# Four graph layers on eight cores: the context product of the last two layers in three rounded passes instead of one full-precision product

## The chip, the cores and the metric

The kernel runs on all 8 cores of one Trainium2 chip. Each core has its own eighth of the graphs and all of the weights, and the cores exchange nothing. The metric is device time in microseconds, that of the slowest core; the median over the runs is compared. Profiles show one execution on the slowest core.

## The reference

128 graphs of 64 tokens with 384 features pass through four groups of layers, each with a residual and a layer norm after it: a directed graph convolution of two layers, a graph attention, a second attention with an adjacency mask, and a relational group of two layers. The change is in the relational group, whose layer is:

```python
for l in range(L):                                    # L = 2
    m_left  = einsum('bsh,oh->bso', h, W_left[l])
    m_right = einsum('bsh,oh->bso', h, W_right[l])
    u_left  = einsum('bih,bjh->bij', h, m_left) / temper
    u_right = einsum('bih,bjh->bij', h, m_right) / temper
    u = u_left * adj_tri + u_left * diag_mask + u_right * swapaxes(adj_tri, 1, 2)
    delta_exp_u = exp(u) * adj
    attention = delta_exp_u / (sum(delta_exp_u, axis=2, keepdims=True) + 1e-10)
    h_lin = einsum('bsh,oh->bso', h, W_lin[l]) + b_lin[l]
    ctx = matmul(attention, h_lin)
    h = relu(_layer_norm(ctx, ln_a[l], ln_b[l]))
```

The division by the row sum is left to the layer norm after the context.

## The kernel before

A core has 16 graphs, taken as 8 pairs of two graphs, that is 128 token rows. Six passes of 8 pairs make 48 items: the code's n, 0 to 47, with `n // PAIRS` the layer (`DIGCN` 0 and 1, `ATTN` 2 and 3, `REL` 4 and 5, so n 32 to 47). Each engine has its program written out: `over_steps` walks over steps, and in every step calls the bodies of the three stages, a later stage beginning while the one before ends. In a body, `item(k)` is the pair that entered the stage k steps ago; the calls in a body, in their order, are the order on that engine's queue. Engines wait for each other by counting semaphores (`Count`, `upto(n)`).

A product with weights is made in three rounded passes (`three`, L512): both factors are kept as a rounded part (`_hi`, type fp32r) and a difference (`_lo`), and hi by hi, hi by lo and lo by hi are added up in one PSUM bank.

A step of the relational stage, for the pair n = item(4), with the value product one pair ahead (item(3)):

- TensorE: `product` (L796, 12 products with 64 columns of weights), `feature_major` (27 passes of 256 columns, L512), `transpose_delta` (L570), `transpose_x` of a later pair (while there is one), `value` of the next pair (9 passes of 384 columns into `LIN_BANK`), `context` (L595, one full-precision product, which the trace shows as two records).
- VectorE: `take_logits` (L1418, reading PSUM, and L1424, reading SBUF twice), `mask` (L1121 and L1122, with the row sum read out after it; it frees `transpose_delta`), `scale_and_offset` (L1174) of an earlier pair, `guard`, in the last layer `residual` and the statistics of z, `take_lo` (L1091, while there is an input transpose), `take_context` (L1154 statistics, L1160, L1165 centring), `take_weights` (L1099, w_lo: one or two parts a step after the contexts of n 32 to 37).
- ScalarE: the exponential (L901), the copy of the m product (L1055), `take_delta_t` (L1040: two copies of 64x64 that keep the two diagonal blocks of the transposed delta), `take_hi` (L844, L849), the copy of the value product into `lin_values` (L1067), `finish` (L884 or L888), `take_weights` (L861, a whole matrix at once, in three of the steps).
- POOL: two products that make the next pair's mask (L1677, L1680), `ctx_scale` and `z_scale` (operations on single columns), `add_bias` (L1665) on `lin_values`, 128x384.

For the first pairs of the stage the input transpose, `take_hi` and `take_lo` stand in the body of the attention stage, ahead of the relational body; POOL's addition of the residual after the second attention (L1656) stands there too.

## Time and profile before

| | |
|---|---|
| median of 3 runs | 381.61 us (381.54 to 382.33) |
| profiled execution | 380.75 us |
| its span, from the first to the last instruction | 379.0 us (cores: 378.1 to 379.0) |
| mean granted TensorE clock | 0.983 to 0.987 on the eight cores |
| TensorE busy | 358.0 us (94%), 3206 matmuls |
| VectorE, ScalarE, POOL busy | 266.3 (70%), 210.2 (55%), 214.6 us (57%) |
| chain that ended last | 88% TensorE, 3% VectorE, 2% POOL, 2% DMA |

The profiled execution's own time is the span and what lies around it. Busy times are of one core; a matmul's record is longer than its share of the engine, since matmuls follow each other in a pipeline, so what one costs is read from the distance of starts.

### The profile page before, as it was taken

What the parts mean: (1) busy time and instruction counts of PE and PEld (TensorE: products, weight loads), DVE (VectorE), ACT (ScalarE), POOL (GpSimd) and SP (SyncE); (2) the same over time, 40 slices, a digit from 0 to 9 for tenths busy, and PEclk for the clock granted to TensorE, in tenths of its full rate; (3) what the DMA queues carried; (4) which work ended last, traced back from release to release, by engine and by line L of the source; (5) the groups of instructions that cost most, each with busy time, mean ns of one, the idle gap of its engine ahead of it and who ended that gap; (6) DMA issues with size and microseconds to landing.
All of it is one profiled execution on the core that took longest, in us unless ns stands there. A gap on an engine that the chain in (4) does not pass through costs nothing.

```text
span 379.0 us, 9366 instructions; the slowest of 8 cores (378.1 to 379.0 us)
## 1 busy us (share of the span) xinstructions
PE 358.0 (94%) x3206; PEld 318.9 (84%) x3206; DVE 266.3 (70%) x738; ACT 210.2 (55%) x464; POOL 214.6 (57%) x413
## 2 busy tenths in 40 slices
PE   8898999999999989999999999999899999999960
PEld 5777898989889989999999989988798998989830
DVE  3558889989997777888776787555565655467584
ACT  4755686766754555654666764755546454453422
POOL 7055545465866533444455667776374645567775
PEclk9999999999999999999999999999999999999985
DMA  7971424202303122113121301523230000001102
GB/s 200 218 245 18 103 65 109 88 6 48 69 5 73 34 45 83 35 40 88 31 81 26 88 25 36 142 58 73 49 92 17 10 15 7 15 10 49 37 22 83
DMA packets 21119, 24.04 MB, mean 63 GB/s; under 512 B 11344, under 2 KB 18000, under 8 KB 21072
## 3 DMA queue, kind: packets, MB, share of 16 engines
q1 hardware_dynamic: 21072, 23.44, 24.3%
q8 instruction: 26, 0.43, 0.5%
q14 instruction: 21, 0.17, 0.2%
HBM read 18.62 MB, written 1.57 MB: 53 GB/s over the span
## 4 chain that ended last, share of the span: by engine, by line
PE 88%; DVE 3%; POOL 2%; DMA 2%; issue 2%; ACT 1%; SPq 1%; POOLq 0%; DVEq 0%; ACTq 0%
PE bank L512 62%; PE bank L546 4%; PE bank L706 3%; PE bank L591 3%; PE bank L723 3%; PE bank L796 3%; PE bank L595 3%; PE bank L678 3%; DMA w_raw<-in_weights 2%; PE bank L607 1%; PE bank L570 1%; PE bank L739 1%; POOL zln L1535 1%; POOL ln L1570 0%; ACT attn_work L960 0%
## 5 line engine op out<-in xcount | busy, mean ns | idle before, releaser
L512 PE MATMUL bank<-w_hi,xt_hi 128*128 128x384 f32 x240 | 86.8, 362 | 0.6 <-DVE w_lo L1106 0.5
L512 PE MATMUL bank<-xt_hi,w_hi 128*128 128x256 f32 x288 | 83.0, 288 | 0.0
L512 PE MATMUL bank<-w_hi,xt_lo 128*128 128x384 f32 x240 | 80.7, 336 | 0.0
L512 PE MATMUL bank<-w_lo,xt_hi 128*128 128x384 f32 x240 | 80.6, 336 | 0.0
L512 PE MATMUL bank<-xt_lo,w_hi 128*128 128x256 f32 x288 | 79.9, 277 | 0.0
L512 PE MATMUL bank<-xt_hi,w_lo 128*128 128x256 f32 x288 | 79.8, 277 | 0.0
L512 PEld LDWEIGHTS bank<-xt_hi,w_hi 128*128 128x128 f32 x288 | 54.1, 188 | 3.3 <-issue 3.1
L1578 POOL TENSOR_TENSOR attn_work<-attn_work,vec 128x384 f32<-128x384 f32 x32 | 33.0, 1053 | 41.9 <-ACT attn_work L912 41.9
L512 PEld LDWEIGHTS bank<-xt_lo,w_hi 128*128 128x128 f32 x288 | 54.1, 188 | 0.0
L512 PEld LDWEIGHTS bank<-xt_hi,w_lo 128*128 128x128 f32 x288 | 54.1, 188 | 0.0
L1091 DVE TENSOR_TENSOR xt_lo<-bank,xt_hi 128x384 fp32r<-128x384 f32 x48 | 26.6, 553 | 36.3 <-ACT whole_inputs L849 25.1
L512 PEld LDWEIGHTS bank<-w_hi,xt_hi 128*128 128x128 f32 x240 | 45.3, 189 | 4.3 <-issue 1.7
L512 PEld LDWEIGHTS bank<-w_lo,xt_hi 128*128 128x128 f32 x240 | 45.4, 189 | 0.0
L512 PEld LDWEIGHTS bank<-w_hi,xt_lo 128*128 128x128 f32 x240 | 45.1, 188 | 0.0
L1631 POOL TENSOR_TENSOR attn_work<-attn_work,top 128x384 f32<-128x384 f32 x32 | 26.6, 831 | 20.2 <-DVE top L1339 18.1
L912 ACT ACTIVATE attn_work<-bank 64x384 f32<-64x384 f32 x64 | 31.1, 486 | 10.9 <-PE bank L512 8.6
L969 ACT ACTIVATE attn_work<-attn_work 128x384 f32<-128x384 f32 x32 | 16.8, 525 | 30.5 <-POOL attn_work L1631 30.5
L844 ACT ACTIVATE xt_hi<-bank 128x384 fp32r<-128x384 f32 x48 | 23.6, 494 | 17.9 <-PE bank L546 15.1
L1665 POOL TENSOR_TENSOR graph_work<-graph_work,vec 128x384 f32<-128x384 f32 x16 | 16.0, 1002 | 29.7 <-ACT graph_work L1067 29.3
L1532 POOL TENSOR_SCALAR zln<-zmv 128x1 f32<-128x1 f32 x32 | 7.9, 247 | 40.4 <-DVE zmv L1194 39.3
L884 ACT ACTIVATE normed<-z,zln 128x384 f32<-128x384 f32 x31 | 22.0, 709 | 11.8 <-POOL zln L1538 11.7
L1099 DVE TENSOR_TENSOR w_lo<-w_raw,w_hi 128x384 fp32r<-128x384 f32 x48 | 28.1, 607 | 0.0
(138 smaller groups left out, 771.1 us busy)
## 6 DMA issues: line engine op xcount, KB each, us to landing
w_raw<-in_weights SPq DMA_DIRECT2D x18, 576.0 KB, 5.2
v_in<-v_kept_tile SPq DMA_DIRECT2D x64, 49.5 KB, 2.0
vec<-in_vectors SPq DMA_DIRECT2D x6, 288.0 KB, 4.9
normed<-in_x SPq DMA_DIRECT2D x8, 192.0 KB, 8.7
edges<-in_adj SPq DMA_DIRECT2D x48, 32.0 KB, 1.7
out<-normed SPq DMA_DIRECT2D x8, 192.0 KB, 1.9
vec<-in_vectors SPq DMA_DIRECT2D x2, 480.0 KB, 6.6
vec<-in_vectors SPq DMA_DIRECT2D x4, 192.0 KB, 5.9
```

The costliest lines, as they stand in the source:

```text
L512: last = nc.tensor.matmul(outp, l(c), r(c), start=(c == 0 and k == 0), stop=(c == C - 1 and k == 2))
L546: last = nc.tensor.transpose(turned(n)[:, c * P:(c + 1) * P], source(n)[:, c * P:(c + 1) * P], ident[:, :])
L591: last = nc.tensor.matmul(bank[halves[g], ctx_bank(n), 0:D], delta2[:, b, halves[g]], values[:, b, g * D:(g + 1) * D], start=True, stop=True)
L844: nc.scalar.activation(xt_hi[:, n % 4].rearrange("p c i -> p (c i)"), turned(n), ACT.Copy).then_inc(xt_hi_ready.sem, 1)
L884: nc.scalar.activation(target(n), z_of(n), ACT.Identity, bias=zln[:, n % 2, 2:3], scale=zln[:, n % 2, 1:2]).then_inc(fin_ready.sem, 1)
L912: last = nc.scalar.activation(values[to, n % 2, g * D:(g + 1) * D], bank[halves[g], side_bank(n, m), 0:D], ACT.Copy)
L969: nc.scalar.activation(probs[:, 2 * first:2 * end], shifted[:, 2 * first:2 * end], ACT.Exp, scale=SCALE[n // PAIRS]).then_inc(probs_ready[ ...
L1091: nc.vector.tensor_tensor(xt_lo[:, n % 4].rearrange("p c i -> p (c i)"), turned(n), xt_hi[:, n % 4].rearrange("p c i -> p (c i)").bitcast( ...
L1099: nc.vector.tensor_tensor(w_lo[:, w, c], w_raw[:, m % RAW, c], w_hi[:, w, c].bitcast(fp32), ALU.subtract).then_inc(weights_lo, 1)
L1578: nc.gpsimd.tensor_tensor(both, both, vec[:, n // PAIRS % 2, g], ALU.add).then_inc(sides_kept[g].sem, 1)
L1631: nc.gpsimd.tensor_tensor(shifted[:, slots], scores[:, slots], top[:, n % 2, slots].unsqueeze(2).broadcast_to([P, count, N]), ALU.subtract ...
L1665: nc.gpsimd.tensor_tensor(lin_values[:, n % 2], lin_values[:, n % 2], vec[:, n // PAIRS % 2, 0], ALU.add).then_inc(lin_kept.sem, 1)
```

## The change

The context of the pairs n 32 to 45 (`in_parts`; the last two pairs keep the old product) is made of three passes of rounded factors. Its left factor, the transposed delta, is split into `delta_t_hi` (ScalarE rounds it while it copies it out of PSUM, in place of the plain copy) and `delta_t_lo` (VectorE, the difference, two blocks of 64x64). Its right factor, the value product with its bias, is now added by VectorE straight out of PSUM (`sum_lin`, in place of ScalarE's copy and POOL's `add_bias`), rounded by ScalarE at the head of the next step (`take_lin_hi`) and subtracted by POOL, also in the next step and ahead of the mask products (`take_lin_lo`). `lin_parts` lies in the tile `inputs`, which the first attention used. The parts of delta outside the two blocks are set to zero once, at the start of POOL's queue.

```diff
@@ -98,6 +98,8 @@
 
 
         graph_work = sb("graph_work", [P, 21 * P])
+        delta_t_hi = sb("delta_t_hi", [P, 2, P], fp32r)
+        delta_t_lo = sb("delta_t_lo", [P, 2, P], fp32r)
 
         def work(first, *shape):
             flat = graph_work[:, first:first + int(np.prod(shape))]
@@ -157,6 +159,7 @@
         heads = sb("heads", [P, D])
 
 
+        lin_parts = inputs[:, :, :, :].rearrange("p (b k) c i -> p b k (c i)", b=2)
         ht_hi, ht_lo = inputs[:, 0:2], inputs[:, 2:4]
 
         bank = ctx.enter_context(nc.psum_tensor("bank", [P, 8, 512], fp32))
@@ -348,6 +362,10 @@
         def stage_of(n):
             return n // RUN
 
+        def in_parts(n):
+
+            return n // PAIRS in REL and n < LAST - 1
+
         def next_input(s, item):
 
             return item(0) if s < RUN else RUN + s
@@ -554,7 +572,7 @@
                 elif n == 2:
                     pe.wait_ge(*(value_raw[m] if m < 2 else own_kept).upto(0))
                 elif value_ready[m].has(n - 1):
-                    read = value_raw[m] if m < 2 else own_kept
+                    read = lin_summed if in_parts(n - 1) else lin_raw if n == LAST else value_raw[m] if m < 2 else own_kept
                     pe.wait_ge(*read.upto(n - 1))
                 elif v_kept.has(n - 1):
                     pe.wait_ge(*v_kept.upto(n - 1))
@@ -590,6 +608,12 @@
                     for g in range(2):
                         last = nc.tensor.matmul(bank[halves[g], ctx_bank(n), 0:D], delta2[:, b, halves[g]],
                                                 values[:, b, g * D:(g + 1) * D], start=True, stop=True)
+                elif in_parts(n):
+                    pe.wait_ge(*lin_lo_ready.upto(n))
+                    lin_hi, lin_lo = lin_parts[:, b, 0], lin_parts[:, b, 1]
+                    for k, (l, r) in enumerate(((delta_t_hi[:, b], lin_hi), (delta_t_hi[:, b], lin_lo),
+                                                (delta_t_lo[:, b], lin_hi))):
+                        last = nc.tensor.matmul(bank[:, CTX_BANK[2], 0:D], l, r, start=k == 0, stop=k == 2)
                 else:
                     pe.wait_ge(*lin_kept.upto(n))
                     last = nc.tensor.matmul(bank[:, CTX_BANK[2], 0:D], delta_t[:, b], lin_values[:, b],
@@ -1036,13 +1060,27 @@
                     act.wait_ge(*delta_t_ready.upto(n))
                     if ctx_ready.has(n - 2):
                         act.wait_ge(*ctx_ready.upto(n - 2))
+                    if n == 2 * RUN:
+                        act.wait_ge(lo_rows_set, 1)
+                    to, done = (delta_t_hi, delta_hi_ready) if in_parts(n) else (delta_t, delta_parts_ready)
                     for half in halves:
-                        done = nc.scalar.activation(delta_t[half, n % 2, half], bank[half, TURNED_BANK[2], half],
+                        last = nc.scalar.activation(to[half, n % 2, half], bank[half, TURNED_BANK[2], half],
                                                     ACT.Copy)
-                    done.then_inc(delta_parts_ready.sem, 1)
+                    last.then_inc(done.sem, 1)
+
+                def take_lin_hi(n):
+                    act.wait_ge(*lin_summed.upto(n))
+                    if n < 2 * RUN + 2:
+                        act.wait_ge(*proj_ready.upto(3 * PAIRS - 1))
+                    if ctx_ready.has(n - 2):
+                        act.wait_ge(*ctx_ready.upto(n - 2))
+                    nc.scalar.activation(lin_parts[:, n % 2, 0], lin_values[:, n % 2], ACT.Copy
+                                         ).then_inc(lin_hi_ready.sem, 1)
 
                 def body(s, item):
                     n = item(4)
+                    if n is not None and in_parts(n):
+                        take_lin_hi(n)
                     if n is not None and n != LAST:
                         exponentials(n)
                     if item(3) == LAST:
@@ -1060,12 +1098,12 @@
                     if own_input(s, item) is not None:
                         take_hi(item(0))
                     t = item(3)
-                    if t is not None:
+                    if t is not None and not in_parts(t):
                         act.wait_ge(*value_ready[0].upto(t))
                         if ctx_ready.has(t - 2):
                             act.wait_ge(*ctx_ready.upto(t - 2))
                         nc.scalar.activation(lin_values[:, t % 2], bank[:, LIN_BANK, 0:D], ACT.Copy
-                                             ).then_inc(value_raw[0].sem, 1)
+                                             ).then_inc(lin_raw.sem, 1)
                     if t == LAST:
                         take_delta_t(LAST)
                     if item(6) is not None:
@@ -1424,6 +1462,22 @@
                     nc.vector.tensor_tensor(logits[:, b, 0:N], masked_u[:, b, 0], masked_u[:, b, 1], ALU.add
                                             ).then_inc(logits_ready.sem, 1)
 
+                def take_delta_lo(n):
+                    dve.wait_ge(*delta_hi_ready.upto(n))
+                    dve.wait_ge(lo_rows_set, 1)
+                    for half in halves:
+                        last = nc.vector.tensor_tensor(
+                            delta_t_lo[half, n % 2, half], bank[half, TURNED_BANK[2], half],
+                            delta_t_hi[half, n % 2, half].bitcast(fp32), ALU.subtract)
+                    last.then_inc(delta_parts_ready.sem, 1)
+
+                def sum_lin(n):
+                    dve.wait_ge(*value_ready[0].upto(n))
+                    if lin_lo_ready.has(n - 2):
+                        dve.wait_ge(*lin_lo_ready.upto(n - 2))
+                    nc.vector.tensor_tensor(lin_values[:, n % 2], bank[:, LIN_BANK, 0:D], layer_vector(n, 0), ALU.add
+                                            ).then_inc(lin_summed.sem, 1)
+
                 def take_context(n):
                     ctx_statistics(n)
                     ctx_aggregate(n)
@@ -1453,8 +1507,12 @@
                     if norm:
                         z_statistics(ended)
                         z_aggregate(ended)
+                    if n is not None and in_parts(n):
+                        take_delta_lo(n)
                     if own_input(s, item) is not None:
                         take_lo(item(0))
+                    if item(3) is not None and in_parts(item(3)):
+                        sum_lin(item(3))
                     if n is not None and n < LAST - 1:
                         take_context(n)
                     take_weights(split_at(2, s))
@@ -1508,6 +1566,8 @@
             step(nc.gpsimd.memset(v_kept_tile[:, :, :, :, :], 1.0))
             nc.gpsimd.memset(biggest[:, :, :], 0.0).then_inc(v_tiles_set, 1)
             step(nc.gpsimd.memset(delta_t[:, :, :], 0.0))
+            step(nc.gpsimd.tensor_copy(delta_t_hi[:, :, :], delta_t[:, :, :]))
+            nc.gpsimd.tensor_copy(delta_t_lo[:, :, :], delta_t[:, :, :]).then_inc(lo_rows_set, 1)
             step(nc.gpsimd.memset(pair_rows[:, :], 0.0))
             for quarter in range(4):
                 rows = slice(quarter * HD, (quarter + 1) * HD)
@@ -1660,14 +1720,24 @@
                 return body
 
             def relational_steps():
+                def take_lin_lo(n):
+                    pool.wait_ge(*lin_hi_ready.upto(n))
+                    if ctx_ready.has(n - 2):
+                        pool.wait_ge(*ctx_ready.upto(n - 2))
+                    nc.gpsimd.tensor_tensor(lin_parts[:, n % 2, 1], lin_values[:, n % 2],
+                                            lin_parts[:, n % 2, 0].bitcast(fp32), ALU.subtract
+                                            ).then_inc(lin_lo_ready.sem, 1)
+
                 def add_bias(n):
-                    pool.wait_ge(*value_raw[0].upto(n))
+                    pool.wait_ge(*lin_raw.upto(n))
                     nc.gpsimd.tensor_tensor(lin_values[:, n % 2], lin_values[:, n % 2], vec[:, n // PAIRS % 2, 0],
                                             ALU.add).then_inc(lin_kept.sem, 1)
 
                 def body(s, item):
                     layer_begins(2, s - 3)
                     n = item(3)
+                    if item(4) is not None and in_parts(item(4)):
+                        take_lin_lo(item(4))
                     if n is not None:
                         b = n % 2
                         pool.wait_ge(*edges_loaded.upto(n))
@@ -1687,7 +1757,7 @@
                         ctx_scale(item(4))
                     if item(6) is not None and item(6) // PAIRS in NORMED:
                         z_scale(item(6))
-                    if n is not None and n != LAST:
+                    if n is not None and n != LAST and not in_parts(n):
                         add_bias(n)
                 return body
 
```

(Left out: the declarations of the new semaphores, and a counter, `LastTwo`, that serves the last two pairs.)

## Rows read from the trace of the kernel before

**Rows 1.** Windows, a step of the last two layers: length, busy per engine, clock, DMA.

```profile
297.67:304.40 6.73, 6.73 (x56) 6.01 (x55) 4.35 (x13) 4.13 (x10) 3.65 (x7) 1.00 0.03 6
```

**Rows 2.** Chain of waits near 268 us: start, us, what.

```profile
268.40 0.95 DVE graph_work L1424
```

**Rows 3.** Timeline, TensorE, near 19 and 292 us: start, us, instruction.

```profile
18.84 0.34 PE L512 MATMUL bank<-w_hi,xt_lo 128*128 128x384 f32 x1
19.10 0.57 PE L607 MATMUL bank<-graph_work 128*64 128x64 f32 x12
...
290.34 0.27 PE L570 MATMUL bank<-ident,graph_work 128*128 128x128 f32 x1
...
292.17 0.34 PE L512 MATMUL bank<-w_hi,xt_lo 128*128 128x384 f32 x1
292.34 0.81 PE L595 MATMUL bank<-graph_work 128*128 128x384 f32 x2
293.08 0.88 PE L796 MATMUL bank<-m_kept,whole_inputs 128*64 128x128 f32 x12
```

**Rows 4.** Timeline, ScalarE, steps of n = 35 and 36.

```profile
291.30 0.43 ACT L1040 ACTIVATE graph_work<-bank 64x64 f32<-64x64 f32 x2
...
299.27 0.49 ACT L1067 ACTIVATE graph_work<-bank 128x384 f32<-128x384 f32 x1
299.65 0.52 ACT L888 ACTIVATE hidden_or_k<-y_b 128x384 f32<-128x384 f32 x1
300.07 1.16 ACT L861 ACTIVATE w_hi<-w_raw 128x1152 fp32r<-128x1152 f32 x1
```

**Rows 5.** Timelines, POOL and TensorE, step of n = 32; in brackets idle before, and releaser.

```profile
268.25 1.01 POOL L1656 TENSOR_TENSOR z<-heads,normed 128x384 f32<-128x384 f32 x1 [2.58 <-DVE heads L1371]
...
270.21 0.33 PE L570 MATMUL bank<-ident,graph_work 128*128 128x128 f32 x1 [1.06 <-DVE dsum L1122]
```

**Rows 6.** Timeline, POOL, its first bias additions (four in one line).

```profile
19.70 3.94 POOL L1578 TENSOR_TENSOR attn_work<-attn_work,vec 128x384 f32<-128x384 f32 x4 [9.82 <-ACT attn_work L912]
```

**Rows 7.** Timeline, VectorE, from take_lo to the mask of n = 37.

```profile
299.39 0.56 DVE L1091 TENSOR_TENSOR xt_lo<-bank,xt_hi 128x384 fp32r<-128x384 f32 x1 [2.44 <-ACT whole_inputs L849]
299.91 0.57 DVE L1154 BATCH_NORM_STATS2 stats<-bank 128x6 f32<-128x384 f32 x1
...
301.26 1.16 DVE L1099 TENSOR_TENSOR w_lo<-w_raw,w_hi 128x384 fp32r<-128x384 f32 x2
...
303.49 0.08 DVE L1122 DVE_READ_ACCUMULATOR2_ANT dsum<- 128x1 f32 x1
```

**Rows 8.** Timelines, ScalarE, VectorE and TensorE, step of n = 34.

```profile
281.32 0.49 ACT L849 ACTIVATE whole_inputs<-bank 128x384 f32<-128x384 f32 x1
...
282.62 0.23 DVE L1424 TENSOR_TENSOR graph_work<-graph_work 128x64 f32<-128x64 f32 x1
...
283.46 0.08 DVE L1122 DVE_READ_ACCUMULATOR2_ANT dsum<- 128x1 f32 x1
...
283.94 0.27 PE L570 MATMUL bank<-ident,graph_work 128*128 128x128 f32 x1
```

**Rows 9.** Timeline, TensorE, step of n = 44.

```profile
350.88 0.27 PE L570 MATMUL bank<-ident,graph_work 128*128 128x128 f32 x1
...
352.56 0.81 PE L595 MATMUL bank<-graph_work 128*128 128x384 f32 x2
```

**Rows 10.** Timelines, VectorE and POOL, near 75 us (two POOL additions in one line).

```profile
75.55 0.99 DVE L1099 TENSOR_TENSOR w_lo<-w_raw,w_hi 128x384 fp32r<-128x384 f32 x1
...
75.11 2.31 POOL L1578 TENSOR_TENSOR attn_work<-attn_work,vec 128x384 f32<-128x384 f32 x2 [2.76 <-ACT attn_work L912]
```

**Rows 11.** Timelines, POOL, VectorE and TensorE, step of n = 33.

```profile
276.66 0.35 POOL L1677 TENSOR_TENSOR graph_work<-edges,triangle 128x64 f32<-128x64 f32 x1
...
276.74 0.34 DVE L1122 CUSTOM_DVE_ANT_0 graph_work<-graph_work,edges 128x64 f32<-128x64 f32 x1
...
277.15 0.33 PE L570 MATMUL bank<-ident,graph_work 128*128 128x128 f32 x1
```

More of the change, by code:

```diff
@@ L196, in upto @@
                 return self.sem, self.order.index(n) + 1
+        class LastTwo(Count):
+            def upto(self, n):
+                return self.sem, n - LAST + 2
         class Loads(Count):
@@ L243, in four_graph_layers @@
         value_ready = [Count(f"value_ready{m}", GRAPH if m == 0 else DIGCN) for m in range(3)]
-        value_raw = [Count(f"value_raw{m}", GRAPH if m == 0 else DIGCN) for m in range(2)]
+        value_raw = [Count(f"value_raw{m}", DIGCN) for m in range(2)]
         own_kept = Count("own_kept", DIGCN)
-        lin_kept = Count("lin_kept", REL)
+        lin_kept = LastTwo("lin_kept", REL)
+        lin_raw = LastTwo("lin_raw", REL)
+        lin_summed = Count("lin_summed", REL)
+        lin_hi_ready = Count("lin_hi_ready", REL)
+        lin_lo_ready = Count("lin_lo_ready", REL)
+        delta_hi_ready = Count("delta_hi_ready", REL)
+        lo_rows_set = semaphore("lo_rows_set")
         sides_kept = [Count(f"sides_kept{g}", DIGCN) for g in range(2)]
```

## The prediction, made before the changed kernel was run

> **What bounds the kernel now.** I read the windows by step first: over the last two layers a step with an input transpose takes 6.73 us, and TensorE is busy for all of it, VectorE for 4.35, ScalarE for 4.13, POOL for 3.65 [rows 1]. So every 0.1 us that goes from TensorE's step comes off the end, and every 0.1 us that TensorE has to wait is added. The other engines have room on the mean; what can hurt is the order on their queues, which I read from their timelines. Then the chain of waits: it runs over TensorE there, but near 268 us a VectorE addition of 64 columns, L1424, stands in it with 0.95 us [rows 2], and that line decides most of what follows. I call the pairs of the last two layers by the code's n, 32 to 47, and T(n) the transpose of delta (L570) that follows a pair's mask and precedes its context.
>
> **What it gives TensorE.** The last value matmul starts at 292.17, the full-precision context at 292.34, the product after it at 293.08: 0.74 us for the context [rows 3]. Rounded passes of the same 128x384 shape start 0.17 us apart (292.17 to 292.34) [rows 3]. The third pass will be followed by products with 64 columns of weights; where a rounded pass was followed by such a one, at 18.84, the next started 0.26 later [rows 3]. So the context becomes 0.17 + 0.17 + 0.26 = 0.60, or 0.61 with 0.173 a pass: 0.13 less. If the switch to narrow weights cost nothing any more, it would be 0.74 - 0.52 = 0.22. Fourteen contexts (n 32 to 45) change: 1.8 us, at most 3.1. I take 1.8, because the switch stays. The Trainium skill ("FP8 and Floating Point Precision", TensorE Precision Notes) counts four passes for a true FP32 product; by it one pass of 0.17 goes, 2.4 us in all, a little more than the rows give.
>
> **What it adds to the others.** ScalarE: the PSUM copy of 0.49 goes, and a rounding copy from SBUF, by the nearest row 0.52 (L888), comes at the head of the next step [rows 4]: a wash, but later. POOL: the bias add goes and a subtraction of the same 128x384 shape comes, about 1.0 each by L1656 [rows 5], but later in the step and ahead of the two mask products. The two copies at the start of POOL's queue fall into 9.82 us in which it waits for ScalarE before its first bias add [rows 6], so they cost nothing; without that cover they would delay the first contexts by their own length, under 1 us. VectorE: sum_lin, 0.52 by the spacing of the same shape at 299.39 and 299.91 [rows 7], in line before the statistics of the context, and two 64x64 differences before the context: between 0.23 (one L1424 [rows 8], the other hidden in its pipeline) and 0.46, and I take 0.37.
>
> **The difference of delta.** With an input transpose between T and the context there are 2.0 us (290.34 to 292.34 [rows 3]), and ScalarE's parts end 291.73, 1.39 after T [rows 4]; with 0.37 and 0.08 of signalling that is 1.84: hidden. For n 44 and 45 there is no such transpose: T at 350.88, the context at 352.56 [rows 9], 1.68 later. So 0.2 each, 0.4 in all (0 to 0.6).
>
> **The place of sum_lin.** Where take_lo stands between T and the next mask (n from 36 on), VectorE's line of take_lo, statistics, w_lo, logits and mask grows by 0.52, and the next T comes 0.13 earlier. For n = 37 the masked row sum is read out by 303.57 [rows 7], and T is two steps of 6.73 after 290.34 [rows 1, 3], at 303.80: a margin of 0.23 becomes -0.42, and TensorE waits that long. That step has two w_lo, 1.16 together [rows 7]. With one (n = 36) the margin is half a microsecond more and lasts within 0.1; with none (n 39 on) it is 1.3. For n 33 to 35 and 44, 45 VectorE is idle before the context, and sum_lin is hidden there.
>
> **The place of POOL's subtraction.** This is the large term. A VectorE operation with both inputs in SBUF and a POOL operation hold each other up: L1424 took 0.95 instead of 0.23 and ended at 269.35, as POOL's residual addition, 268.25 to 269.26, did [rows 2, 5, 8]. A w_lo begun at 75.55 took 0.99 inside two POOL additions, which took 2.31 instead of twice 1.0 [rows 10]: they take turns, whole operations at a time. The Trainium skill ("SBUF — State Buffer", Who interferes with whom) calls it an exclusive lock for the whole instruction; if the two shared the port instead, about half of the losses below would remain, and these rows agree with the lock. Until now POOL's addition ran under statistics and centring, which read PSUM. The subtraction waits for sum_lin and ScalarE, so it starts where VectorE's w_lo, logits and masks are:
> - n = 32: it queues behind the residual addition, 269.25 to 270.25, over the mask for which TensorE already waits 1.06 us [rows 5]. 0.45 to 0.75; I take 0.6.
> - n = 33: at 276.66 a mask product of POOL (0.35) got in between the halves of the mask; the second was done at 277.08, and T followed at 277.15, with no margin [rows 11]. Now 1.0 us stands in that place: 0.65 to 0.75; 0.7.
> - n = 34: ScalarE's plain copy ends at 281.81; rounding until 282.2, subtraction 282.3 to 283.3, over L1424 at 282.62. Held until 283.2, 0.6, and the masks then meet the mask products; the margin was 0.40 (283.54 to 283.94) [rows 8]. 0.2 to 0.55; 0.4.
> - n = 35: two w_lo again, with a margin like that of n = 37 before, and the subtraction gets its turn between them: 0.6 to 1.0; 0.7.
> - n = 37: finish moves up to 299.27, the weight copy to 299.69 to 300.85, rounding ends at 301.3, subtraction 301.35 to 302.35 [rows 4]. VectorE comes to its two w_lo at 301.26 + 0.52 = 301.78 [rows 7], waits 0.5, and gives a turn to a mask product between them, 0.15. With the 0.42 above: 1.0 (0.8 to 1.1).
> - n 36 and 38 come after a late T, when ScalarE's copy of the m product is already done, so that take_lo starts some 0.6 earlier after T: 0.15 together (0 to 0.5).
> - n 39 to 45: L1424 is held by 0.2, and of the 1.3 some 0.6 is left: nothing.
>
> Sum: 0.6 + 0.7 + 0.4 + 0.7 + 1.0 + 0.15, and 0.4 for n 44 and 45: 3.95 lost, 1.8 gained, +2.1. With the ends 2.7 to 5.25 are lost: +0.9 to +3.4. The profiled execution took 380.75, its span 379.0 and 1.75 around it, and is 0.86 under the median of the runs shown, 381.61. So 382.85 for that execution and 383.7 for the median.
>
> **Rivals.**
> (a) The subtraction does not meet VectorE: it reaches POOL early enough, or runs under work that reads PSUM, as the bias add did. Then 0.42 (n = 37), 0.15 (n = 34, the difference of delta) and 0.4 remain: 1.0 lost against 1.8 gained, 380.8; and 379.5 if a context saves 0.22. For it: the collisions hang on tenths of a microsecond. Against: L1424 in the chain, and that the subtraction waits for sum_lin, behind which VectorE's other operations follow at once. It decides if the collisions cost under 0.8 us in all.
> (b) About half of them happen: some 2 us lost against 1.8, 381.8, within 0.7 of no change.
> (c) The passes save nothing, because each costs 0.04 more where its operands were just written or the mode changes; the losses stay: 381.6 + 3.95 = 385.6. Against: the value product's nine passes start 0.17 apart.
> That the last two layers do not set the end is excluded by the 6.73 of 6.73.
>
> **Chances.** Forecast 0.5, (a) 0.25, (b) 0.17, (c) 0.08. A measurement of this kernel tells about 0.2%, 0.76 us, from no change. Faster by more than that: 0.2, most of (a). Within it: 0.24, made of (b), 0.05 of (a) and 0.02 of the forecast's edge. Slower: 0.56. The range, 380.6 to 385.2, takes in the forecast's own 382.5 to 385.0, all of (b) and the nearer half of (a); the far part of (a) and most of (c), 0.2, are left out.
>
> **What would show it.** In the profile after: 0.61 from the last value matmul's successor to the product, for n 32 to 45; waits of TensorE at T for VectorE's masked sum of 0.4 to 1.0 at n = 32, 33, 34, 35 and 37, and none from 39 to 43, whose steps are 6.60 us; the subtraction at 1 us with a w_lo, a logits sum or a mask stretched over it; waits of the context for the difference of delta at n 44 and 45 alone, of 0.2. I am wrong if the waits at T are missing, if others as long stand elsewhere, or if the steps from 39 to 43 did not shrink.

## The result and the profile after

The changed kernel took 384.74 us (median), the kernel before, run beside it, 382.18: a ratio of 1.0069, 95% interval 1.0053 to 1.0085, some 2.6 us slower. The profiled execution took 383.96, its span is 382.2 against 379.0. The forecast was 2.1 us slower.

The page of the profile after, busy time of each engine and shares of the chain that ended last:

```profile
PE 358.1 (94%) x3220; PEld 321.2 (84%) x3220; DVE 281.7 (74%) x780; ACT 211.9 (55%) x464; POOL 216.5 (57%) x415
...
PE 81%; DVE 6%; issue 4%; POOL 3%; ACT 2%; DMA 2%; SPq 0%; POOLq 0%; ACTq 0%; DVEq 0%
```

TensorE is busy for 358.1 us, 358.0 before, in a longer span: its share of the chain fell from 88% to 81%, and the engines that it waits for have more of it. VectorE has 15 us more.

I read the change from one stretch, from T(32) to T(47), since the start of a core differs between executions of any kernel by up to 4 us (the transpose of n = 1 began between 14.5 and 18.4 us on the cores of these traces). Windows of that stretch: first the kernel before, then the one after (length, busy of PE, PEld, DVE, ACT, POOL, granted clock, DMA):

```profile
270.21:364.39 94.18, 93.64 (x744) 82.93 (x745) 55.89 (x180) 45.59 (x113) 56.12 (x114) 1.00 0.12 32
```

```profile
271.54:367.49 95.95, 93.63 (x759) 85.27 (x759) 71.47 (x221) 47.24 (x112) 56.81 (x115) 1.00 0.13 32
```

1.77 us longer, all of it time in which TensorE is not busy (2.32 against 0.54), and T(32) itself waits 0.43 longer [rows 5]. With the 0.36 that was lost near the start (below) that makes the 2.6. Timeline of TensorE, after, the transposes of n = 32, 33, 34, 35 and 37, with the idle time before each and its releaser:

```profile
271.54 0.33 PE L588 MATMUL bank<-ident,graph_work 128*128 128x128 f32 x1 [1.49 <-DVE dsum L1160]
...
279.06 0.33 PE L588 MATMUL bank<-ident,graph_work 128*128 128x128 f32 x1 [0.70 <-DVE dsum L1160]
...
286.08 0.33 PE L588 MATMUL bank<-ident,graph_work 128*128 128x128 f32 x1 [0.21 <-DVE dsum L1160]
...
292.52 0.27 PE L588 MATMUL bank<-ident,graph_work 128*128 128x128 f32 x1
...
306.65 0.33 PE L588 MATMUL bank<-ident,graph_work 128*128 128x128 f32 x1 [0.67 <-DVE dsum L1160]
```

What made them wait is seen at POOL's subtraction (L1727) and VectorE's line beside it; timelines, after, n = 33, 34, 35 and 37:

```profile
277.88 1.04 POOL L1727 TENSOR_TENSOR inputs<-graph_work,inputs 128x384 fp32r<-128x384 f32 x1
...
277.95 1.04 DVE L1160 CUSTOM_DVE_ANT_0 graph_work<-graph_work,edges 128x64 f32<-128x64 f32 x1
...
284.08 1.03 POOL L1727 TENSOR_TENSOR inputs<-graph_work,inputs 128x384 fp32r<-128x384 f32 x1 [2.62 <-ACT inputs L1077]
...
284.10 0.28 DVE L1456 TENSOR_TENSOR graph_work<-bank,graph_work 128x128 f32<-128x128 f32 x1
284.41 0.77 DVE L1462 TENSOR_TENSOR graph_work<-graph_work 128x64 f32<-128x64 f32 x1
...
289.20 1.01 POOL L1727 TENSOR_TENSOR inputs<-graph_work,inputs 128x384 fp32r<-128x384 f32 x1 [1.20 <-ACT inputs L1077]
...
289.88 1.34 DVE L1137 TENSOR_TENSOR w_lo<-w_raw,w_hi 128x384 fp32r<-128x384 f32 x2
...
303.41 1.02 POOL L1727 TENSOR_TENSOR inputs<-graph_work,inputs 128x384 fp32r<-128x384 f32 x1 [2.88 <-ACT inputs L1077]
...
303.77 1.67 DVE L1137 TENSOR_TENSOR w_lo<-w_raw,w_hi 128x384 fp32r<-128x384 f32 x2
```

A mask product of 64 columns that took 0.34 in [rows 11] takes 1.04 and ends just behind POOL's subtraction (278.99 and 278.92); the addition of [rows 8], 0.23 there, takes 0.77, while L1456 ahead of it, which reads one operand from PSUM, takes 0.28 beside the same subtraction, as it does without one. The w_lo pair of [rows 7], 1.16 there, takes 1.67 for n = 37, where the subtraction had begun 0.36 before it, but 1.34 for n = 35, where it had begun 0.68 before.

The context itself, TensorE's timeline after, n = 36 and n = 44:

```profile
301.21 0.51 PE L616 MATMUL bank<-inputs,delta_t_hi 128*128 128x384 f32 x2
...
301.83 0.88 PE L820 MATMUL bank<-m_kept,whole_inputs 128*64 128x128 f32 x12
...
353.47 0.27 PE L588 MATMUL bank<-ident,graph_work 128*128 128x128 f32 x1
...
355.41 0.62 PE L616 MATMUL bank<-inputs,delta_t_hi 128*128 128x384 f32 x2
...
356.14 0.88 PE L820 MATMUL bank<-m_kept,whole_inputs 128*64 128x128 f32 x12
```

0.62 from its start to the product where nothing is waited for (0.74 before [rows 3]). For n = 44 it starts 1.94 after T, not 1.68 [rows 9], and takes 0.73.

### The profile page after: what moved, and what is told of

It is laid out like the page before. It is cut to its first block, busy times and chain, and to the rows that moved or that the text cites. A ratio compares the mean times of both kernels' runs of the same rounds, so it can differ in the third digit from the quotient of the medians.

```text
span 382.2 us, 9478 instructions; the slowest of 8 cores (381.3 to 382.2 us)
## 1 busy us (share of the span) xinstructions
PE 358.1 (94%) x3220; PEld 321.2 (84%) x3220; DVE 281.7 (74%) x780; ACT 211.9 (55%) x464; POOL 216.5 (57%) x415
## 4 chain that ended last, share of the span: by engine, by line
PE 81%; DVE 6%; issue 4%; POOL 3%; ACT 2%; DMA 2%; SPq 0%; POOLq 0%; ACTq 0%; DVEq 0%
PE bank L530 56%; PE bank L564 4%; PE bank L730 3%; PE bank L747 3%; PE bank L609 3%; PE bank L820 3%; PE bank L702 3%; PE bank L616 2%; DMA w_raw<-in_weights 2%; PE bank L631 1%; PE bank L588 1%; PE bank L763 1%; DVE w_lo L1137 1%; DVE stats L1192 1%; POOL zln L1595 1%
## 5 line engine op out<-in xcount | busy, mean ns | idle before, releaser
L1727 POOL TENSOR_TENSOR inputs<-graph_work,inputs 128x384 fp32r<-128x384 f32 x14 | 14.3, 1022 | 26.8 <-ACT inputs L1077 23.9
L1137 DVE TENSOR_TENSOR w_lo<-w_raw,w_hi 128x384 fp32r<-128x384 f32 x48 | 29.0, 627 | 0.0
```

The lines of the kernel that those rows point to most:

```text
L1137: nc.vector.tensor_tensor(w_lo[:, w, c], w_raw[:, m % RAW, c], w_hi[:, w, c].bitcast(fp32), ALU.subtract).then_inc(weights_lo, 1)
L1727: nc.gpsimd.tensor_tensor(lin_parts[:, n % 2, 1], lin_values[:, n % 2], lin_parts[:, n % 2, 0].bitcast(fp32), ALU.subtract).then_inc(lin_l ...
```

## The experiments

Lengths of the steps, T(n) to T(n+1), in us, from the starts of TensorE's transposes in each trace (the names of the runs are short for those below; the step of n = 46 is 1.56 in all of these):

| n | before | after | split | gain | nudge8 | gate | fewer |
|---|---|---|---|---|---|---|---|
| 32 | 6.94 | 7.52 | 7.63 | 6.82 | 6.83 | 7.51 | 6.69 |
| 33 | 6.79 | 7.02 | 7.14 | 6.65 | 6.73 | 7.02 | 6.74 |
| 34 | 6.40 | 6.44 | 6.46 | 6.38 | 6.30 | 6.43 | 6.46 |
| 35 | 6.73 | 6.65 | 6.78 | 6.71 | 6.63 | 6.63 | 6.73 |
| 36 | 6.73 | 7.48 | 7.49 | 6.71 | 6.63 | 7.46 | 6.62 |
| 37 | 6.72 | 6.77 | 6.78 | 6.70 | 6.62 | 6.76 | 6.73 |
| 38 | 6.73 | 6.66 | 6.77 | 6.71 | 6.63 | 6.61 | 6.73 |
| 39 to 42, each | 6.73 | 6.66 | 6.77 | 6.71 | 6.63 | 6.71 | 6.63 |
| 43 | 6.72 | 6.75 | 6.76 | 6.70 | 6.62 | 6.71 | 6.63 |
| 44 | 6.41 | 6.66 | 6.77 | 6.38 | 6.30 | 6.30 | 6.32 |
| 45 | 5.54 | 5.80 | 5.92 | 5.42 | 5.44 | 5.65 | 5.46 |

**The two halves of the change.** My theory: the split work costs some 4 us, the passes give 1.8 back. First the split work alone, with the old product (which reads the value itself, so that `sum_lin` waits for the context of n - 2).

```diff
                 elif in_parts(n):
                     pe.wait_ge(*lin_lo_ready.upto(n))
-                    for k, (l, r) in enumerate(((delta_t_hi[:, b], lin_hi), (delta_t_hi[:, b], lin_lo),
-                                                (delta_t_lo[:, b], lin_hi))):
...
+                    last = nc.tensor.matmul(..., delta_t_hi[:, b].bitcast(fp32), lin_values[:, b], ...)
```

> The split work alone: the changed kernel with all its copies, differences, waits and POOL's subtraction, but the context product is the single full precision pass over the rounded transpose and the whole value (so the difference of the transpose is worked out and left out of the product). Theory (the split work costs about 4.0 us, the passes give back 1.4 to 1.8): 1.4 to 1.8 us slower than the changed kernel, 4.0 to 4.4 slower than the kernel before (ratio 1.011), with the same waits of the transposes of n 32, 33, 34 and 37. Rival (the waits come from the passes, not from the split): equal to the kernel before within 0.5 us.

Ratio to the kernel before 1.0093 (1.0062 to 1.0124). Windows of the stretch, and two of TensorE's transposes in it (n = 33 and 37):

```profile
273.59:370.72 97.13, 94.96 (x744) 82.46 (x745) 71.16 (x221) 47.20 (x112) 56.73 (x115) 1.00 0.12 31
```

```profile
281.22 0.33 PE L588 MATMUL bank<-ident,graph_work 128*128 128x128 f32 x1 [0.69 <-DVE dsum L1158]
...
309.09 0.33 PE L588 MATMUL bank<-ident,graph_work 128*128 128x128 f32 x1 [0.56 <-DVE dsum L1158]
```

The waits are there without the passes: they belong to the split. It costs 97.13 - 94.18 = 2.95 and 0.42 at T(32), 3.4 in all and not 4.0; what the passes give back in its company is 97.13 - 95.95 = 1.2, less than the theory's 1.4 to 1.8.

Then the passes alone, without a split: three times the same rounded product, the differences left out.

```diff
+                elif in_parts(n):
+                    for k in range(3):
+                        last = nc.tensor.matmul(bank[:, CTX_BANK[2], 0:D], delta_t_hi[:, b], lin_round[:, b, 0],
+                                                start=k == 0, stop=k == 2)
```

> The three passes alone: the kernel before, but for n 32 to 45 the context product runs as three passes over one rounded factor pair (POOL's own bias addition writes the rounded factor, ScalarE's copy of the transpose writes the other); no difference is worked out, so the output is three times the rounded product there. The zero rows of the rounded transpose are cleared by VectorE at the start, so POOL's list of instructions is as long as before. Theory (a pass set saves 0.13 us per context, the split work costs the rest): the stretch from the product of n=32 to the transpose of n=47 falls from 99.4 to 97.6 us, no transpose waits longer than before, the kernel is 1.8 us faster than the kernel before (ratio about 0.995). Rival (the passes save nothing once weight switches are counted): 99.4 us and a ratio of 1.000.

Neither: the ratio is 1.0001 (0.9970 to 1.0033), and the stretch falls by 0.61, not 1.8:

```profile
271.64:365.21 93.57, 93.03 (x758) 86.42 (x759) 55.14 (x180) 45.59 (x113) 58.30 (x114) 1.00 0.12 32
```

By steps (the table), n = 32, 33 and 45 give 0.12, 0.14 and 0.12; the eleven between give 0.02 or 0.03 each. The product is short there too (0.61 for n = 36). What took it back is the block of 27 passes of 256 columns behind it. Timeline of TensorE, passes alone, the context of n = 36, the product behind it, and the last passes of the block with T(37):

```profile
300.20 0.69 PE L603 MATMUL bank<-inputs,delta_t_hi 128*128 128x384 f32 x3
300.81 0.88 PE L808 MATMUL bank<-m_kept,whole_inputs 128*64 128x128 f32 x12
...
303.85 0.28 PE L519 MATMUL bank<-xt_hi,w_hi 128*128 128x256 f32 x1
...
304.91 0.27 PE L577 MATMUL bank<-ident,graph_work 128*128 128x128 f32 x1
```

The same place in the kernel before:

```profile
302.77 0.28 PE L512 MATMUL bank<-xt_hi,w_hi 128*128 128x256 f32 x1
...
303.80 0.27 PE L570 MATMUL bank<-ident,graph_work 128*128 128x128 f32 x1
```

Nine passes take 1.06 us, 0.118 each, and 1.03, 0.114 each, before. From the second pass of the block to the last the mean is 0.1176 behind every context of n 34 to 44, and 0.1138 to 0.1140 behind all 13 of the kernel before: 26 times 0.0037 is 0.10 us a step, most of the 0.13. It is not the clock: the granted clock is 1.00 (the level of 2.4 GHz) in both stretches. In the changed kernel both paces occur: on the core shown 0.1176 behind n = 34, 37 and 43, the quicker one (0.1133 to 0.1142) behind the others; the other cores have the slow one at partly other n.

**What the pace hangs on.** An idle pass of 8 columns behind the three, and of 64:

```diff
                                                 start=k == 0, stop=k == 2)
+                    last = nc.tensor.matmul(bank[:, CTX_BANK[2], D:D + 8], delta_t_hi[:, b],
+                                            lin_round[:, b, 0, 0:8], start=True, stop=True)
```

> The three passes alone as in the run of that kind, and behind them one more pass of 8 columns into columns of the bank that nobody reads (no use to the result). The passes alone gave 6.71 us a step instead of 6.73, because after them the block of 27 passes of 256 columns ran at 0.1176 us a pass and not at 0.1140. Theory (the pace of the block is set by the phase at which it is entered, and a short pass in between shifts it): the block is back at 0.1140 in most steps, the step is 6.71 less 0.10 plus the 0.02 to 0.06 us of the small pass, 6.63 to 6.67. Rival (the pace follows from the three passes themselves, such as the number of passes without a full precision one): the block stays at 0.1176 and the step becomes 6.73 to 6.77.

> As the run with the extra pass of 8 columns, with 64 columns: a second shift of the phase. Theory: the block's pace is again one of the two (0.1140 or 0.1176 us a pass), not necessarily the same as with 8 columns; with the faster one the step is 6.65 to 6.70 us, with the slower 6.75 to 6.80. Rival (the three passes set the pace): 0.1176 in both runs.

Both bring every block of n 34 to 44, on all eight cores, back to 0.1140 to 0.1142, and the steps to 6.63 and 6.65. With 8 columns the ratio to the kernel before is 0.9958 (0.9935 to 0.9981); with 64 a single execution was measured, 381.14 us. Timeline of TensorE with 8 columns, the idle pass, and the last nine passes of the block with T(38):

```profile
305.67 0.17 PE L605 MATMUL bank<-inputs,delta_t_hi 128*128 128x8 f32 x1
...
308.75 0.28 PE L519 MATMUL bank<-xt_hi,w_hi 128*128 128x256 f32 x1
...
309.77 0.27 PE L577 MATMUL bank<-ident,graph_work 128*128 128x128 f32 x1
```

So the pace does not follow from the three passes as such. The split alone says the same from the other side: three blocks behind its full-precision product ran at 0.1176 to 0.1178 (n = 42 on core 2, n = 34 and 44 on core 3). The idle pass shows that what stands ahead of the block can change its pace. That it is a phase of weight loads against passes is a guess; two widths that both cured it do not show one.

**Where the subtraction stands.** Held back until delta is masked:

```diff
                 def take_lin_lo(n):
                     pool.wait_ge(*lin_hi_ready.upto(n))
+                    pool.wait_ge(*delta_ready.upto(n))
```

> The changed kernel, POOL's subtraction held back until VectorE has masked delta of the same pair, so that it cannot run beside VectorE's adds and mask products of the logits; nothing else. Theory (turns taken with POOL's subtraction make delta late): the waits of the transposes of n=32 (0.43 more than before), 33 (0.70), 34 (0.21) and 37 (0.67) go, the stretch from the product of n=32 to the transpose of n=47 falls from 101.6 to about 99.5 us, 2 us faster than the changed kernel, within 0.7 us of the kernel before. Rival 1 (POOL's queue is the cost: its mask products and scalings now come later still and make something else late): no gain, 101 to 102 us, a new wait on POOL. Rival 2 (the waits come from the longer lists of ScalarE and VectorE): no change from the changed kernel.

Half of it: T(32) waits 0.94, T(33), T(34) and T(37) wait for nothing any more, and yet the stretch is 97.89 us, the ratio 1.0101 (1.0063 to 1.0139). From n = 42 on a new meeting takes more than the old ones did. Timelines of POOL, VectorE and TensorE, n = 44:

```profile
352.23 1.28 POOL L1728 TENSOR_TENSOR inputs<-graph_work,inputs 128x384 fp32r<-128x384 f32 x1 [1.84 <-ACT inputs L1077]
...
352.65 1.26 DVE L1221 SCALAR_TENSOR_TENSOR z<-y_b,normed 128x384 f32<-128x384 f32 x1
...
355.14 0.44 PE L616 MATMUL bank<-inputs,delta_t_hi 128*128 128x384 f32 x1 [0.74 <-DVE delta_t_lo L1469]
```

The residual of the last layer (L1221), which stands ahead of the difference of delta on VectorE, takes 1.26 beside the subtraction, 0.56 for the same n in the changed kernel, and the context waits 0.74 for that difference. My theory held for the place from which the subtraction went. At the place to which it came rival 1 had the outcome, no gain and a new wait, but the wait is for VectorE, and again a turn taken with POOL.

**What kind of meeting it is.** Two copies of one operand in place of the subtraction, and the subtraction in two halves:

```diff
-                    nc.gpsimd.tensor_tensor(lin_parts[:, n % 2, 1], lin_values[:, n % 2], ..., ALU.subtract)
+                    nc.gpsimd.tensor_copy(lin_parts[:, n % 2, 1], lin_values[:, n % 2])
+                    nc.gpsimd.tensor_copy(lin_parts[:, n % 2, 1], lin_values[:, n % 2])
```

> The changed kernel, but POOL's subtraction is replaced by two copies of the value, one after the other, each reading one operand (so the factor called the difference is the whole value there, and the subtraction is left out of the computation); place in POOL's list and total time (about 1.0 to 1.2 us) as before. Theory (what lengthens VectorE's mask products and adds is that POOL and VectorE each read two operands from SBUF, and take turns): beside the copies VectorE's products of 64 columns take 0.22 us again, the waits of the transposes of n=33, 34 and 37 go, and the stretch from the product of n=32 to the transpose of n=47 falls from 101.6 to about 99.5 us. Rival (any POOL work of that length in that place delays VectorE): the waits and 101.6 us stay.

```diff
+                    for cols in (slice(0, D // 2), slice(D // 2, D)):
+                        last = nc.gpsimd.tensor_tensor(lin_parts[:, n % 2, 1, cols], ..., ALU.subtract)
```

> The changed kernel, POOL's subtraction issued as two halves of 192 columns, nothing else. Theory (VectorE's operation gets its turn when POOL's instruction ends, so the wait is at most one instruction of POOL): with instructions of about 0.55 us, VectorE's mask product at n=33 takes about 0.55 instead of 1.04, the waits of the transposes fall from 1.49, 0.70, 0.21 and 0.67 to about 1.25, 0.2, 0 and 0.3 us (as beside the two copies of one operand), the stretch from the transpose of n=32 to that of n=47 from 95.95 to about 95.0. Rival (the turn is lost for the whole time in which POOL has such work queued, or it is the two operands that count): no change, 95.9.

Timelines of POOL and VectorE with the copies, n = 33:

```profile
280.24 0.54 POOL L1728 CAST inputs<-graph_work 128x384 fp32r<-128x384 f32 x1
280.84 0.51 POOL L1730 CAST inputs<-graph_work 128x384 fp32r<-128x384 f32 x1
...
280.34 0.53 DVE L1161 CUSTOM_DVE_ANT_0 graph_work<-graph_work,edges 128x64 f32<-128x64 f32 x1
```

And with the halves, n = 33 (two in one line):

```profile
277.45 1.18 POOL L1728 TENSOR_TENSOR inputs<-graph_work,inputs 128x192 fp32r<-128x192 f32 x2
...
277.53 0.62 DVE L1160 CUSTOM_DVE_ANT_0 graph_work<-graph_work,edges 128x64 f32<-128x64 f32 x1
```

VectorE's product waits for the copy that runs, though it reads one operand, and ends 0.08 behind it (280.86 and 280.78), while the second copy still runs; beside the halves likewise, 0.62 instead of 1.04. So one operand of POOL's from SBUF is enough, and the turn changes with POOL's instruction; that VectorE needs two is seen at L1456 above, which was not held. My theory in the first of these runs was wrong on POOL's operands and right on the turns. The waits of T(33) fall from 0.70 to 0.18 and 0.29, that of T(34) goes, and T(37) still waits 0.32 and 0.54. The stretch is 95.45 and 95.81 us, not 95.0: the context of n = 34 now waits about 0.25 for the difference of delta, and six and five blocks run at 0.1176. The ratios are 1.0038 (1.0015 to 1.0060) and 1.0064 (1.0039 to 1.0089). The Trainium skill ("SBUF — State Buffer", Who interferes with whom) has it that a VectorE operation with two SBUF inputs contends with any POOL instruction that reads SBUF, and that the loser is blocked, not slowed: both runs agree.

**The wait of the third pass.**

```diff
+                        if k == 2:
+                            pe.wait_ge(*delta_parts_ready.upto(n))
```

> The changed kernel, with one wait moved: the difference of the transpose is waited for ahead of the third pass alone, which is the only one that reads it; the first two wait for the rounded transpose and the value's parts. Theory (in n=44 and 45 the first pass stood waiting for VectorE's difference, in n 38 to 43 its weight load just met it; and a three pass product that is entered without such a stand leaves the next block at 0.1176 us a pass): the steps of n=44 and 45 fall from 6.66 and 5.80 to about 6.38 and 5.45 us, while those of n 38 to 43 go from 6.66 to 6.71, although the product itself gets shorter (0.65 to 0.61). In all 0.3 us less from the transpose of n=32 to that of n=47 (95.95). Rival (the pace has nothing to do with how the product is entered): n 38 to 43 at 6.61 to 6.62, 0.9 us less in all.

Ratio 1.0059 (1.0038 to 1.0080), the stretch 95.47: 0.48 less. n = 44 and 45 take 6.30 and 5.65, n 39 to 43 6.71 with blocks at 0.1176 (n = 38 alone 6.61, at 0.1138). The product is 0.04 shorter and its step 0.05 longer: the theory, but for n = 45, whose third pass still waits.

**The start.** The clearing copies on VectorE instead of POOL:

```diff
-            step(nc.gpsimd.tensor_copy(delta_t_hi[:, :, :], delta_t[:, :, :]))
-            nc.gpsimd.tensor_copy(delta_t_lo[:, :, :], delta_t[:, :, :]).then_inc(lo_rows_set, 1)
+                        nc.vector.tensor_copy(delta_t_hi[:, :, :], clear)
+                        nc.vector.tensor_copy(delta_t_lo[:, :, :], clear).then_inc(lo_rows_set, 1)
```

> The changed kernel with the two clearing copies at the start taken from POOL and given to VectorE, which is idle there from 1.3 to 5.9 us. Theory (POOL's two extra instructions shift the point at which it fetches its next block of instructions to just ahead of the bias addition at 35.6 us, which then starts 0.36 us late): the 0.36 us that appears on every core between the transposes of n=3 and n=4 is gone, the rest of the trace is as in the changed kernel, the whole 0.3 to 0.4 us faster. Rival (another cause, such as the placement of data): the 0.36 us stays.

From T(3) to T(4) all eight cores take 6.61 or 6.62 us before, 6.99 or 7.00 after, and 6.61 to 6.63 here. Timelines of ScalarE (a value copy) and POOL (the bias addition that waits for it); the kernel before, after, and with the copies on VectorE:

```profile
34.49 0.98 ACT L912 ACTIVATE attn_work<-bank 64x384 f32<-64x384 f32 x2 [0.24 <-PE bank L512]
...
35.62 1.01 POOL L1578 TENSOR_TENSOR attn_work<-attn_work,vec 128x384 f32<-128x384 f32 x1 [3.93 <-ACT attn_work L912]
```

```profile
34.44 0.98 ACT L936 ACTIVATE attn_work<-bank 64x384 f32<-64x384 f32 x2 [0.23 <-PE bank L530]
...
35.92 1.01 POOL L1638 TENSOR_TENSOR attn_work<-attn_work,vec 128x384 f32<-128x384 f32 x1 [4.29 <-ACT attn_work L936]
```

```profile
34.92 0.98 ACT L936 ACTIVATE attn_work<-bank 64x384 f32<-64x384 f32 x2 [0.23 <-PE bank L530]
...
36.05 1.01 POOL L1640 TENSOR_TENSOR attn_work<-attn_work,vec 128x384 f32<-128x384 f32 x1 [3.93 <-ACT attn_work L936]
```

The addition starts 0.15, 0.50 and 0.15 after its copy ends. That two instructions more in POOL's list cost 0.36 us some 25 us later is shown; that it is the fetch of a block of instructions is not: a packet of the queue for instructions begins within 0.14 us of this addition in the kernel before too, and in the split alone the addition is late by the same 0.36 where the nearest packet begins 0.39 ahead of it (core 0) and where it begins 0.73 behind (core 5). The whole kernel's ratio is 1.0063 (1.0034 to 1.0091), a difference too small for that measurement.

**A version that beats both.** Three attempts; in all of them the clearing copies are VectorE's. The first keeps the subtraction back where it met something and ends the passes with n = 43:

```diff
-            return n // PAIRS in REL and n < LAST - 1
+            return n // PAIRS in REL and n < LAST - 3
...
+                    if n - 2 * RUN in (0, 1, 2, 5):
+                        pool.wait_ge(*delta_ready.upto(n))
```

> The changed kernel with what the runs so far point to: POOL's subtraction waits for the mask products of delta only for n 32, 33, 34 and 37 (where it met them, or what leads to them), the passes end with n=43 (n=44 and 45 use the full precision product again, with its own value copy and bias addition), and the clearing copies at the start are VectorE's. Theory: against the changed kernel, the wait at n=32 is shorter by 0.5, the steps of n 32 to 34 by 0.5 together, that of n=36 by 0.65, n=44 and 45 by 0.25 each, and the start by 0.36: 2.5 us in all, which leaves 0 to 0.5 us over or under the kernel before (ratio 0.999 to 1.002). Rival (what the wait frees comes back as late differences, since VectorE's z and scale work reads two operands too): a ratio of 1.004 or more, with waits of the context product.

1.0024 (0.9997 to 1.0051): T(37) waits for nothing, but T(38) waits 0.15 in its place, and the contexts of n = 33 and 34 start 0.2 and 0.3 late. The second takes in what the runs had shown by then:

```diff
-            return n // PAIRS in REL and n < LAST - 1
+            return n in [32, 33, 34, 35, 36, 38, 39, 40, 41, 42, 43, 44, 45]
...
+                        if k == 2:
+                            pe.wait_ge(*delta_parts_ready.upto(n))
...
+                    if n >= 34:
+                        last = nc.tensor.matmul(bank[:, CTX_BANK[2], D:D + 8], delta_t_lo[:, b], lin_hi[:, 0:8], ...)
...
+                    if n in [32, 33, 34]:
+                        pool.wait_ge(*delta_ready.upto(n))
```

> A version meant to beat both: three passes for n 32 to 36 and 38 to 45, the old product for n=37 (whose subtraction met the weights' differences); the third pass alone waits for the difference; an idle pass of 8 columns behind the product from n=34 on; POOL's subtraction behind the mask products of delta for n 32, 33 and 34; the clearing copies on VectorE. From the steps seen so far: 6.68, 6.67, 6.38, 6.65, 6.63, 6.73 for n 32 to 37, 6.63 for each of n 38 to 43, 6.32 and 5.45: 92.9 us from the transpose of n=32 to that of n=47, against 94.2 in the kernel before, and 0.1 less ahead of it: ratio 0.996 to 0.997. Rival (VectorE's longer line in n 32 to 40 makes a new wait wherever one is taken away): 94 to 95 us and a ratio of 0.999 to 1.003.

0.9972 (0.9954 to 0.9990), 380.23 us against 381.29, and 93.95 us for the stretch, a microsecond more than hoped. With n = 37 left out, n = 38 is the one that meets the weights' differences. Timelines of POOL, VectorE and TensorE, that version, n = 38:

```profile
306.99 1.03 POOL L1747 TENSOR_TENSOR inputs<-graph_work,inputs 128x384 fp32r<-128x384 f32 x1 [3.23 <-ACT inputs L1093]
...
307.61 1.42 DVE L1153 TENSOR_TENSOR w_lo<-w_raw,w_hi 128x384 fp32r<-128x384 f32 x2
...
310.24 0.33 PE L596 MATMUL bank<-ident,graph_work 128*128 128x128 f32 x1 [0.33 <-DVE dsum L1176]
```

The last leaves n 34, 35, 37 and 38 to the old product as well:

```diff
+            return n in [32, 33, 36, 39, 40, 41, 42, 43, 44, 45]
```

> As the version meant to beat both, with the old product for n 34, 35, 37 and 38 as well (passes for n 32, 33, 36 and 39 to 45; POOL's subtraction behind the mask products for n 32 and 33). In that version the transposes of n=35 and n=38 still waited 0.16 to 0.26 and 0.33 us for VectorE, and the steps of n 34 and 37 took 6.72 and 7.22 us. Theory (the subtractions of n 34, 35 and 38 meet VectorE's lines, those of the pairs kept meet nothing): the steps of n 34, 35, 37 and 38 become 6.40, 6.73, 6.73 and 6.73, the stretch from the transpose of n=32 to that of n=47 falls from 93.95 to about 93.1 us (94.2 in the kernel before), ratio to the kernel before 0.995 to 0.997. Rival (the meeting moves on to the next pair in passes, n=36 or n=39, as it moved from 37 to 38): a new wait of 0.3 us or more at one of these two, 93.7 us or more.

0.9967 (0.9946 to 0.9988), 380.21 us against 381.44; windows of the stretch, and TensorE's timeline, T(32) and T(38):

```profile
271.12:364.29 93.17, 92.63 (x762) 86.02 (x763) 66.23 (x209) 47.21 (x113) 58.23 (x116) 1.00 0.12 33
```

```profile
271.12 0.33 PE L596 MATMUL bank<-ident,graph_work 128*128 128x128 f32 x1 [0.94 <-DVE dsum L1176]
...
311.09 0.27 PE L596 MATMUL bank<-ident,graph_work 128*128 128x128 f32 x1
```

93.17, as worked out; no transpose but T(32) waits, and on this core every block runs at the quicker pace (on six others the one of n = 33, which has no idle pass, runs at 0.1176 or 0.1178, on core 4 that of n = 44 too). This version and the one before it are faster than the kernel before, by some 0.3%; between the two the measurement does not decide.

## Why the prediction came out, and what failed in it

The sign and the size held (+2.1 forecast, +2.6 measured, inside the range), but not by every term: losses and the gain were put too high, and two terms were missing, so that the sum came near in part by luck. The losses, as forecast and as the steps of the split alone exceed those of the kernel before:

| term | forecast | measured |
|---|---|---|
| n = 32, mask under the subtraction | 0.6 | 0.42 |
| n = 33, the same | 0.7 | 0.69 |
| n = 34, logits under the subtraction | 0.4 | 0.35 |
| n = 35, w_lo pair | 0.7 | 0.05 |
| n = 37, w_lo pair and longer line | 1.0 | 0.76 |
| n 36 and 38 | 0.15 | 0.10 |
| n 38 to 43, first weight load meets the difference | 0 | 0.24 |
| n 44 and 45, difference not hidden | 0.4 | 0.74 |
| two copies at POOL's start | 0 | 0.36 |

- **The turns** were right: shown by the stretched instructions, by L1456, which was not stretched, by the split alone, and by the runs that moved, halved or replaced the subtraction. Rival (a) and rival (b) are out.
- **n = 35 failed.** I placed the subtraction there as late as for n = 37. Without the value copy ScalarE has nothing to wait for in that step: its rounding ended at 289.12 and POOL's subtraction began at 289.20, 0.68 ahead of the w_lo pair, and most of it was over when VectorE came. T(35) waits for nothing; the 0.05 is the start after the wait of T(34), whose next pass follows it by 0.08 instead of 0.03. The wait that the change removed from ScalarE was taken into account for n = 37 and not here.
- **n 36 and 38** came near for another reason: neither T(36) nor T(38) waits. In the split alone 0.05 is the product of n = 35, 0.78 instead of 0.74, and 0.05 the start after the wait of T(37).
- **The gain failed.** 0.13 per context is right for the product (0.74 to 0.61), and wrong for the step: alone it gives 0.61 us in 14 contexts, not 1.8, because the block behind the product then runs at 0.1176 instead of 0.1139 us a pass; beside the split it gives 1.2. Rival (c), that the passes save nothing, had the outcome for 11 of 14 contexts when they stand alone, but by another cause: no pass of the context became dearer.
- **n 39 to 43** did not come to 6.60: 6.66, or 6.75 where the block was slow; the first pass meets the difference (0.65 for the product where 0.61 was forecast).
- **n = 44 and 45** cost more than 0.2 each, as the two differences of 64x64 took 0.46 and not 0.37, and the first weight load, which waits with them, is no longer hidden: 0.26 later and 0.12 longer.
- **The copies at POOL's start** were costed at nothing, with the wait for ScalarE as cover. The cover held for their time; the 0.36 came 25 us later.

So 3.7 were lost, the 0.36 at the start included, and 1.2 gained, where 3.95 and 1.8 stood: +2.5, not +2.1. The terms of the losses were off by 1.2 one way and 0.9 the other, and nearly cancelled.

## What to carry to other kernels

Before work is moved to POOL, list what VectorE reads twice from SBUF in the time in which it will run: the two go in turns, an instruction at a time, and moving it later only changes the partner, unless that place has been read as well. A saving on TensorE's queue is to be checked over the whole step, down to the next wait, not over the products that were changed. The wait for an operand belongs ahead of the first pass that reads it.

## What had not been expected of the hardware

- The pace of a run of passes of 256 columns has two levels, 0.1133 to 0.1142 and 0.1176 to 0.1178 us a pass, at the same granted clock of 1.00. It is set at the block's beginning: from the seventh pass on none of the 1456 blocks in these traces (13 on each of eight cores in 14 traces) went from one to the other. An idle pass of 8 columns between the three passes and the product changed it in 11 of 11 blocks when nothing else was changed, and it is worth 0.10 us in 27 passes. In the second attempt above two blocks with that pass in front (n = 34 and 44, on core 6, the one shown) were slow all the same, so it is no sure cure; what sets the pace stays open.
- Two instructions more in POOL's list delayed a later instruction of POOL by 0.36 us, on all eight cores, with nothing else to be seen that it waits for. The Trainium skill ("Runtime: NRT & Kernel Launch", Instruction fetch mechanics) says that an engine fetches its instructions in blocks while it executes, and that this is mostly hidden. No run here shows whether this was such a fetch.
- POOL's copy of one operand holds VectorE's operation on two as its subtraction does (0.53 us, until the copy ended, where the same product takes 0.21 to 0.23 for n = 35 to 47 of that run).
